# A mixture-of-experts layer: first shared group scaled by itself and placed between the routers, three of the eight routers in column strips

**Profile.** How to read it: one execution, slowest core, us unless ns; L and a number is a source line. 1 busy time by engine, 2 the same in 40 slices (tenths; PEclk the granted TensorE clock), 3 DMA queues, 4 the chain that set the end, 5 groups by cost and what they waited for, 6 DMA issues and landing times.

```text
span 586.1 us, 9625 instructions
## 1 busy us (share of the span) xinstructions
PE 568.5 (97%) x2594; PEld 280.3 (48%) x2594; DVE 412.4 (70%) x911; ACT 309.3 (53%) x595; POOL 172.5 (29%) x247
## 2 busy tenths in 40 slices
PE   5899999999999999999999999999999999999997
PEld 1224746556473444444434444444444465655646
DVE  2588788777887676667566666666664278797976
ACT  2667858243535676677676666666655221122220
POOL 0000000000344233323233322333200388776850
PEclk9999999999999999999999999999999999999999
DMA  8999949835638999999999999999993677989792
GB/s 284 401 385 377 334 144 323 286 109 181 229 83 186 245 264 252 262 260 263 228 251 247 259 210 232 247 233 261 237 203 100 231 235 232 369 314 349 239 328 82
DMA packets 176545, 145.86 MB, mean 249 GB/s; under 512 B 119728, under 2 KB 136112, under 8 KB 176496
## 3 DMA queue, kind: packets, MB, share of 16 engines
q1 hardware_dynamic: 165696, 109.85, 70.1%
q0 software_dynamic: 10800, 35.40, 20.3%
HBM read 89.24 MB, written 28.05 MB: 200 GB/s over the span
## 4 chain that ended last, share of the span: by engine, by line
PE 49%; DMA 14%; DVE 13%; SPq 9%; POOL 6%; ACT 5%; issue 4%; DVEq 0%; POOLq 0%; ACTq 0%
PE bank L1248 16%; PE bank L1182 14%; PE bank L1264 9%; PE bank L1197 6%; POOL wexp L575 5%; DMA htx<-in_xT 3%; SPq L448 3%; SPq L441 3%; PE bank L1161 2%; DMA wexp<-in_xT 2%; DVE wexp L806 2%; DMA htx<-in_w_up 2%; DMA htx<-gs_t 2%; DMA area<-in_w_up 1%; DVE gs_t L976 1%
## 5 line engine op out<-in xcount | busy, mean ns | idle before, releaser
L1264 PE MATMUL bank<-wexp,htx 128*128 x426 | 103.3, 379 | 2.9 <-issue 1.8
L1248 PE MATMUL bank<-wexp,xb 128*128 x432 | 99.0, 379 | 0.7 <-issue 0.7
L1248 PE MATMUL bank<-wexp,area 128*128 x420 | 96.4, 379 | 0.0
L1182 PE MATMUL bank<-xb,swgu 128*128 128x512 f16 x384 | 83.7, 379 | 0.4 <-DVE xb L853 0.4
L536 POOL COPY idx_e<-slot_tok 128x1 int32<-128x1 int32 x71 | 14.8, 209 | 235.1 <-DVE xb L988 119.4
L1182 PE MATMUL bank<-htx,swgu 128*128 128x512 f16 x384 | 83.7, 379 | 0.0
L540 POOL DMA_INDIRECT area<-in_x,idx_e x71 | 72.4, 1019 | 13.9 <-POOL idx_e L536 10.8
L575 POOL DMA_INDIRECT wexp<-slot_rows,idx_c x64 | 70.6, 1104 | 18.4 <-issue 11.6
L1264 PEld LDWEIGHTS bank<-wexp,htx 128*128 128x128 f16 x426 | 41.0, 98 | 55.1 <-issue 7.1
L1248 PEld LDWEIGHTS bank<-wexp,xb 128*128 128x128 f16 x432 | 41.7, 98 | 53.1 <-issue 4.0
L1248 PEld LDWEIGHTS bank<-wexp,area 128*128 128x128 f16 x420 | 40.8, 98 | 50.0 <-issue 1.5
(11 more groups left out here) (157 smaller groups left out, 687.4 us busy)
## 6 DMA issues: line engine op xcount, KB each, us to landing
slot_rows<-area SPq DMA_DIRECT2D x71, 256.0 KB, 3.6
htx<-in_xT SPq DMA_DIRECT2D x5, 1024.0 KB, 10.2
wexp<-in_w_gate SPq DMA_DIRECT2D x9, 512.0 KB, 8.8
wexp<-in_w_up SPq DMA_DIRECT2D x9, 512.0 KB, 9.6
area<-in_w_down SPq DMA_DIRECT2D x9, 512.0 KB, 5.8
wexp<-in_xT SPq DMA_DIRECT2D x4, 1024.0 KB, 13.9
acc<-in_xT SPq DMA_DIRECT2D x4, 1024.0 KB, 9.2
acc<-in_x SPq DMA_DIRECT2D x4, 1024.0 KB, 5.8
```

The source lines that it names most:

```text
L1182: last = mm(ps[b][:, :], swgu[:, which, wp, k, m * P:(m + 1) * P], xhl[:, xp, k, :], start=n == 0, stop=n == 3 * KH - 1)
L1248: last = mm(ps_gu[b][:, :], xts[b][:, xp * KH + k, :], w, start=n == 0, stop=n == 3 * KH - 1)
L1264: last = mm(ps_y[b][:, :], hts[:, b, hp * KM + m, :], w, start=n == 0, stop=n == 3 * KM - 1)
```

**Timings so far.**

- median of 3 runs: 589.24 us (585.03 to 589.61)
- profiled execution: 587.91 us, span 586.1 us
- TensorE matmuls busy: 568.5 us (97%)
- VectorE / ScalarE / GpSimd busy: 412.4 (70%) / 309.3 (53%) / 172.5 us (29%)
- TensorE busy in 0-10, 10-20, 20-30, 30-40, 40-50 us: 4.54, 7.71, 9.95, 10.00, 9.10 us
- DMA in 0-10, 10-20, 20-30, 30-40 us: 242, 393, 396, 385 GB/s
- granted clock of TensorE: 1.00 in every stretch

**Computes.**

```python
logits = (x @ wt.T + repeat(g @ wg.T, s)) / 2          # router, 8 experts
scores = softmax(logits)
topk_w, topk_idx = top_k(scores, 2); topk_w /= topk_w.sum(-1)
y_all[e] = (leaky(x @ w_gate[e]) * (x @ w_up[e])) @ w_down[e]      # 256 wide
y = sum over the two chosen experts of topk_w * y_all
p = (leaky(x @ sw_gate) * (x @ sw_up)) @ sw_down                   # shared, 512 wide
out = x + y + p
```

**Change tried.** Group 0 gets a scale of its own from its own squares (`X0`); VectorE alone splits it. The routers go in the order 0 to 7. TensorE does routers 0 to 4, shared tile 0 (all products with high weights first), router 5, tile 1, routers 6 and 7. Routers 5 to 7 use four strips of 32 columns, one for each quarter of the features, into four bands of 32 partitions. The transpose of the logits becomes a matmul with a selection matrix (times 0.5) that also adds the four bands. The condition's part of the logits is computed for all tokens in one matmul and added later. The copies of `x` of groups 1 and 2 stay where the router read them and are not loaded again. The order of measuring the expert weights, of the expert choice and of the rank matmuls is moved accordingly. Cut to its core:

```diff
-MEASURE_A = [[gu(1)], [gu(2)], [gu(3)], [gu(4)], [gu(6)], [gu(7)]] + [[]] * 10
-MEASURE_B = [[dn(1)], [dn(2)], [dn(3)], [dn(4)], [dn(6)], [dn(7)]] + [[]] * 10
-MEASURE_DOWN = [[gu(5), dn(5)], [], [], []]
+MEASURE_A = [[], [], [gu(2)], [dn(3)], [gu(6)], [gu(7)]] + [[]] * 10
+MEASURE_B = [[], [gu(0), dn(0), gu(1), dn(1)], [dn(2), gu(3)], [gu(4)], [dn(6)], [dn(7)]] + [[]] * 10
+MEASURE_DOWN = [[dn(4), gu(5), dn(5)], [], [], []]
...
+COLS = P // KH
+STRIPS_AT = 5
...
         def x_router(g):
-            at = (g - 4) * KH * GT
-            return (flat(xa), xb[:, :], htx[:, 0:2048], htx[:, 2048:4096])[g] if g < 4 else wexp[:, at:at + KH * GT]
+            if g in (0, 6, 7):
+                return {0: flat(xa), 6: hot_t[:, E_SIZE:E_SIZE + KH * GT], 7: area2[:, :]}[g]
+            at = {1: E_SIZE, 2: 3 * E_SIZE // 2, 3: 0, 4: KH * GT, 5: 2 * KH * GT}[g]
+            return wexp[:, at:at + KH * GT]
+
+        def x_home(g):
+            v = x_router(g) if g < HOMES else flat(xa)
+            return v.rearrange("p (k t) -> p k t", k=KH)
...
+                if n == gu(2):
+                    sp.wait_ge(lt_mm, NG)
+                    sp.wait_ge(biasin_ok, 1)
+                    sp.wait_ge(bias_mm, 1)
+                    sp.wait_ge(xsq_act, NG // 2)
+                    sp.wait_ge(xsq_dve, NG // 2)
...
+            pool.wait_ge(xsq_dve, 1)
+            nc.gpsimd.partition_all_reduce(sq_all[:, X0:X0 + 1], x_squares[:, 0:1], P, bass.bass_isa.ReduceOp.add).then_inc(x0all_ok, 1)
...
-            measure(gu(0))
-            x_high(0)
-            measure(dn(0))
-            act.wait_ge(exp_in, 1)
-            A(prob, keep, ACT.Exp).then_inc(exp_ok, 1)
+            square_x(1)
+            square(SG)
+            high(SG)
+            square_x(3)
+            square(SU)
+            high(SU)
+            square_x(5)
+            act.wait_ge(cst_in, 48)
+            A(tri[:, :], cst[:, C_TRI:C_TRI + P], C)
+            A(ones[:, :], cst[:, C_TRI:C_TRI + P], C, bias=1.0, scale=0.0).then_inc(cast, 1)
             for g in range(EARLY):
                 for m in range(KS):
                     s = g * KS + m
+                    if s == 2:
+                        act.wait_ge(exp_in, 1)
+                        A(prob, keep, ACT.Exp).then_inc(exp_ok, 1)
                     shared_gate(s, m % 2, first=s < 2)
...
+                    if s == 0:
+                        square_x(7)
...
+            def first_scale():
+                dve.wait_ge(x0all_ok, 1)
+                power(sq_all[:, X0:X0 + 1], half_exp[:, X0:X0 + 1], scale[:, X0:X0 + 1], inv[:, X0:X0 + 1]).then_inc(x0scale_ok, 1)
+                dve.wait_ge(x0scale_ok, 1)
+
+            def first_split():
+                src = x_home(0)
+                for k in range(KH):
+                    V.tensor_scalar(xhl_early[:, 0, k, :], src[:, k, :], scale[:, X0:X0 + 1], None, ALU.mult).then_inc(xhi_ok, 1)
+                for k in range(KH):
+                    dve.wait_ge(xhi_ok, k + 1)
+                    V.scalar_tensor_tensor(xhl_early[:, 1, k, :], src[:, k, :], scale[:, X0:X0 + 1], xhl_early[:, 0, k, :],
+                                           ALU.mult, ALU.subtract).then_inc(xlo_ok, 1)
+
+            def logits_out(g):
+                dve.wait_ge(lt_mm, g + 1)
+                if g >= 2:
+                    dve.wait_ge(log_tr, g - 1)
+                rows = NE if g < STRIPS_AT else P
+                V.tensor_copy(lt[0:rows, g % 2, :], ps_lt[g % 2][0:rows, :]).then_inc(lt_ok, 1)
+
...
+            square_x(0)
+            first_scale()
+            first_split()
+            logits_out(0)
+            logits_out(1)
+            chunk_scale(SG)
+            square_x(2)
+            logits_out(2)
+            chunk_low(SG)
+            logits_out(3)
+            chunk_scale(SU)
+            dve.wait_ge(scale_ok, 2)
+            V.tensor_scalar(inv_sh[:, 0, :], inv[:, SG:SU + 1], inv[:, X0:X0 + 1], None, ALU.mult).then_inc(sh0_ok, 1)
+            chunk_low(SU)
+            logits_out(4)
+            square_x(4)
+            bias_terms()
+            dve.wait_ge(sh0_ok, 1)
             for g in range(EARLY):
                 for m in range(KS):
                     s = g * KS + m
+                    if s == 1:
+                        logits_out(5)
+                        square_x(6)
+                        bias_out()
                     if s == 2:
-                        counts()
+                        first_choice()
                     if s == 3 * KS:
                         token_slots()
                     shared_h(s, m, ht_early, LOW_A[s])
-                    if s == 0:
+                    if s == 1:
+                        logits_out(6)
+                        logits_out(7)
+                    if s == 2:
                         second_choice()
-                    if s == 1:
+                        x_scale()
+                    if s == 3:
...
-            def logits_tr(j):
-                pe.wait_ge(lt_ok, j + 1)
+            def router(g):
+                if g:
+                    pe.wait_ge(xt_in[g], 16)
+                if g >= 2:
+                    pe.wait_ge(lt_ok, g - 1)
+                for k in range(KH):
+                    if g == 0:
+                        pe.wait_ge(x1_in[k], 16)
+                    xk = x_router(g)[:, k * GT:(k + 1) * GT]
+                    if g < STRIPS_AT:
+                        last = mm(ps_lt[g % 2][0:NE, :], wt_sb[:, k, 0:NE], xk, start=k == 0, stop=k == KH - 1)
+                    else:
+                        last = mm(ps_lt[g % 2][k * COLS:(k + 1) * COLS, :], wt_sb[:, k, :], xk, start=True, stop=True,
+                                  tile_position=(0, k * COLS))
+                last.then_inc(lt_mm, 1)
+
+            def logits_tr(g):
+                if g == 0:
+                    pe.wait_ge(cst_in, 48)
+                pe.wait_ge(lt_ok, g + 1)
+                rows = NE if g < STRIPS_AT else P
                 for t in range(TPG):
-                    c = order[j] * TPG + t
-                    last = nc.tensor.transpose(ps_log[:, c * NE:(c + 1) * NE], lt[:, j % 2, t * P:(t + 1) * P],
-                                               ident[0:NE, 0:NE])
+                    c = g * TPG + t
+                    last = mm(ps_log[:, c * NE:(c + 1) * NE], lt[0:rows, g % 2, t * P:(t + 1) * P],
+                              cst[0:rows, C_SEL:C_SEL + NE], start=True, stop=True)
                 last.then_inc(log_tr, 1)
 
-            for j, g in enumerate(order):
-                if j:
-                    pe.wait_ge(xt_in[g], 16)
-                if j >= 2:
-                    pe.wait_ge(lt_ok, j - 1)
-                for k in range(KH):
-                    if j == 0:
-                        pe.wait_ge(x1_in[k], 16)
-                    last = mm(ps_lt[j % 2][0:NE, :], wt_sb[:, k, :], x_router(g)[:, k * GT:(k + 1) * GT],
-                              start=k == 0, stop=k == KH - 1)
-                last.then_inc(lt_mm, 1)
-                if j == 0:
-                    pe.wait_ge(cst_in, 48)
-                    mm(ps_bias[0:NE, 0:NG], wg_sb[:, :], cond_sb[:, :], start=True, stop=True).then_inc(bias_mm, 1)
-                if j >= 1:
-                    logits_tr(j - 1)
-            logits_tr(NG - 1)
+            def bias_sums():
+                pe.wait_ge(biasin_ok, 1)
+                mm(ps_bias[:, 0:NG * NE], cst[0:G, C_ONE:C_ONE + P], bias_in[:, :, :].rearrange("p g e -> p (g e)"),
+                   start=True, stop=True).then_inc(bias_mm, 1)
+
+            def first_gate_up():
+                halves = ((0, ps_g[0]), (1, ps_u[0]))
+                for which, ps in halves:
+                    pe.wait_ge(hi_ok, which + 1)
+                    for k in range(KH):
+                        if which == 0:
+                            pe.wait_ge(xlo_ok, k + 1)
+                        for xp in range(2):
+                            mm(ps[:, :], swgu[:, which, 0, k, 0:P], xhl_early[:, xp, k, :], start=k == 0 and xp == 0, stop=False)
+                for which, ps in halves:
+                    pe.wait_ge(lo_ok, which + 1)
+                    for k in range(KH):
+                        last = mm(ps[:, :], swgu[:, which, 1, k, 0:P], xhl_early[:, 0, k, :], start=False, stop=k == KH - 1)
+                last.then_inc(gu_mm, 1)
 
...
+            def ranks():
+                pe.wait_ge(cast, 1)
+                pe.wait_ge(member_ok, 1)
+                pe.wait_ge(h_ok, KS)
+                mem = member[:, :, :].rearrange("p c e -> p (c e)")
+                mm(ps_rank, tri[:, :], mem, start=True, stop=True)
+                mm(ps_cnt, ones[:, :], mem, start=True, stop=True).then_inc(rank_mm, 1)
+
+            router(0)
+            for g in range(1, 5):
+                router(g)
+                logits_tr(g - 1)
+            first_gate_up()
+            router(5)
+            logits_tr(4)
+            bias_sums()
+            gate_up(1, 1, 0, first=True)
+            for g in range(6, NG):
```

(142 more changed lines are left out.)

26 lines of the change are left out of this document (8 added, 18 removed).

**Estimate beforehand.** The prediction took the kernel's head to be bounded by TensorE's router matmuls. Its terms, -1.5 - 8.1 + 2.8 + 3.8 = -3.0 us, gave 586.0 us, range 580.5 to 590.0.

**After the run.** New time over old: 1.014, so slower.

The changed kernel took 598.72 us (median of 4 runs, 593.96 to 599.63) against 589.42 us before: a ratio of 1.014, 95% interval 1.009 to 1.019. It is slower. Timed once more it came to 601.13 us against 590.01 for the kernel before on the same chip, ratio 1.020 (1.0145 to 1.0253). The forecast was 586.0 us, range 580.5 to 590.0.

The account below looks back on a forecast made before the run.

Parts of the forecast that it names:

- The strips of a router group: In the head's router matmuls: four strips run at once, three groups at about 0.9 instead of 3.6 us, 8.1 us off.
- The logits as true matmuls instead of transposes: After each router: true fp32 matmuls, two instructions for one transpose, some 0.35 us more for each of eight groups, 2.8 us.
- the sum: Of the head's terms on TensorE: -1.5 - 8.1 + 2.8 + 3.8 = -3.0 us.
- The gap before the first shared tile: After the eighth router, before the first shared gate and up: TensorE's idle time of 1.5 us goes.
- The wait for VectorE's copies of the logits: After the second shared tile: VectorE copies group 6's logits late, to near 47.4 us, leaving TensorE idle for 3.8 us.
- the end of that tile's matmuls: In the head: the second shared tile's matmuls on TensorE end at 41 us.
- the forecast lead: Gained on TensorE in the head and expected to reach the kernel's end: 3.0 us.
- Behind 49 us TensorE stays full, so the lead should reach the end: After the head: TensorE's order is much the same and it stays full, so the 3.0 us lead lasts.
- The named way to the slower side: In the routers: fp32 strips do not overlap, routers keep 3.6 us, extra matmuls stay, about 591 us.

**Why the prediction was wrong.**

The main cause of the measured outcome is that the new order makes TensorE stand idle and that its clock then falls to half. With the two waits of its first 52 us filled by useless matmuls the same kernel took 593.02 us instead of 601.13, on one chip, against 590.01 before the change: 8.1 of the 11.1 us lost. The mean granted clock was 0.9873 with idle waits, 0.9980 with filled ones and 0.9983 before, and the rise from 0.9873 to 0.9980 alone is worth 6.4 us. In the profiles of these two kernels 2.5 us of the gain are there when the experts start; 4.9 us arise behind, where nothing was filled, and how the filling reaches there is open.

- The strips of a router group (four matmuls on 32 columns each) were forecast to run at once, 0.9 us instead of 3.6. They took 1.06 us; this held, 7.6 us off for three groups. The Trainium skill, "TensorEngine Tiling (Array Packing)", section "Key Properties", says that different tiles can load and multiply in parallel, and the trace agrees: 3.4 times as fast for four strips.
- The logits as true matmuls instead of transposes were forecast at 0.35 us more for each group, 2.8 us. They took 1.05 instead of 0.41 us a group, 5.1 us for eight. This term of the sum was sized at little more than half.
- The gap before the first shared tile, which was to go, was put at 1.5 us. TensorE's own timeline of the kernel before shows 0.49 + 0.41 = 0.9 us of idle time there, as the last group's transposes (0.41 us) stand between:

```profile
40.84 0.41 PE L1149 MATMUL bank<-cst,gs_t 8*128 8x8 f32 x4 [0.49 <-DVE gs_t L840]
41.66 0.59 PE L1182 MATMUL bank<-xb,swgu 128*128 128x512 f16 x2 [0.41 <-DVE xb L853]
```

- The wait for VectorE's copies of the logits was forecast at 3.8 us, behind the second shared tile and the split of the down weights. It came there and was 3.13 us. The mechanism was right, though the end of that tile's matmuls, put at 41 us, came at 45.8.
- A second wait was not seen: VectorE splits group 0 (4.3 us, to 15.9 us) ahead of its copy of that group's logits, so TensorE idled for 1.84 us, and its third router started at 17.7 instead of 16.9 us. Before, it had idled there too, 1.59 us for x, with no low clock behind; with the copy moved ahead of the split it still idled for 1.50 us, and the low clock still followed. So the low clock at this place is in part luck and not the new order alone: in the profiles it came behind 1.84, 2.10, 2.18 and 2.23 us of waiting for these logits, and not behind 1.94 and 2.24.
- The step that failed is that the sum priced each wait at its length. After 1.84 us the third router took 5.21 us instead of 3.60; after 3.13 us the logits matmuls took 3.58 instead of 1.95 us and two shared tiles 12.06 instead of 10.52. That is 4.8 us on top, the largest single term between the forecast lead of 3.0 us and the measured delay of 4.7 us at the first down matmul (67.1 instead of 62.4 us); the logits matmuls, 2.3 us over their forecast, are the next.
- "Behind 49 us TensorE stays full, so the lead should reach the end" failed twice. First, there was no room for a lead: with the copies of groups 6 and 7 moved forward the first down matmul came at 61.0 instead of 67.1 us, yet the experts still started at 176.3 us (176.5 in the changed kernel), since TensorE then waited for VectorE four times (0.90, 0.92, 0.51 and 1.43 us) and ran at half clock for 3.4 us behind the first two. VectorE's choice of experts begins 12 us later than before the change (55.6 against 43.4 us). Secondly, of the 10 us between the two profiles 6.5 arise behind the start of the experts, in work that is the same: the waits at about 190 and 520 us were 2.88 and 2.71 us, not 0.96 and 1.05 (3.6 us more in all), and the clock was low for 3.4 us behind each, which costs 1.7 us each.
- The named way to the slower side, strips that do not overlap, did not happen. Making all routers plain gave 600.35 us, about as much as with strips, because plain routers fill the wait and keep the clock up.

What stays open is why the untouched stages wait longer. From the start of the experts to the end the profile before took 413.1 us and that of the changed kernel 419.6; it was 413.3 and 415.1 us with one or both waits filled, 414.6 in the old kernel with 32 tiny matmuls added at its start, and 418.1 to 421.9 us in every other form of the new order. Not the length of TensorE's program: 14 tiny matmuls at its start left the changed kernel at 420.7 us. Nor only the clock before the experts: with all routers plain the profile shows no low clock there, and still 419.8 us. The profiles are sorted just as well by how late the experts start: where they started at 173.0 to 175.0 us the rest took 413.1 to 415.1 us, and where they started at 175.5 us or later it took 418.1 to 421.9. That a late start itself lengthens the later waits was not tried. Both waits hang on transfers: the one at 190 us ended 0.1 us after ScalarE was released by transposed rows landing, and ahead of the one at 520 us VectorE had waited 1.79 and 1.87 us for gathered rows. So the transfers' timing is the next suspect; it wasn't tried either.

**What to carry to other kernels.**

Price a new wait of a nearly full TensorE at its length plus what the lower clock costs on the work behind it: here 1.84 us cost 1.6 us more and 3.13 us cost 3.2 us more, though waits near 2 us did not always cost anything more. When work is moved into an engine's idle time, list the order of the engine that feeds it too; here one copy of 0.7 us, queued behind the steps of a shared tile and a split of 2.3 us, held up TensorE. And look at the second chain before counting a lead: here TensorE's 6.1 us sooner at the first down matmul ended in waits for VectorE.

**What the runs showed of the hardware.**

A wait does not always cost the clock, and the same wait may or may not. The wait for the first logits was followed by the low clock after 1.84 us in one execution of the changed kernel and not after 2.24 us in another; 1.50 and 1.67 us of waiting for x were followed by it, 1.59 us not. All three waits of 3.1 us in the first 55 us were. The low clock lasted 3.4 us after the short waits and 6.8 us after those of 3.1 us. That it depends on more than the wait fits the Trainium skill, "TensorE: Matmul & The Clock Gate", section "What's actually happening", by which the monitor's windows run freely and are not set by the kernel's start; no run here shows the windows themselves.
